# Attention's weights times values as plain float32, two heads side by side on the array's columns

### Which function is being tuned?

```python
src_trans = (einsum('bsf,of->bso', ctx, W_src) + b_src) * mask[:, :, None]
src_key, src_val = split(src_trans, 2, axis=2)
scores = einsum('bthd,bshd->bhts', q, k) / sqrt(32)
scores = where(mask == 0, -inf, scores)
attn = softmax(scores, axis=-1)
tgt_update = einsum('bhts,bshd->bthd', attn, v).reshape(b, t, 256)
out = einsum('btf,of->bto', concatenate([tgt, tgt_update]), W_out) + b_out
```

### Which lines change?

A unit becomes two heads and one block of 128 keys. For each head `attend` is one plain float32 matmul with 64 columns (32 of V, 32 of ones); the first head's result goes to partitions 0 to 63 of the bank, the second's to 64 to 127, over four units. The exponentials and V are no longer split, the multiplication of V by the mask's column falls away, `finish` comes once in four units with four transposes of 128 partitions, and the division writes `u_buf` directly. The subtraction that gives `ctx_l` moves from VectorE to GpSimd in all batches.

```diff
 # scores (TensorE)
-                        k = 2 * u + i
-                        ins = engine.matmul(STP[n % 2][:, i, :], KS[0:98, z, h, 128 * k:128 * k + 128],
-                                            QS[0:98, z, h, :], start=True, stop=True)
+                        ins = engine.matmul(STP[n % 2][:, i, :], KS[0:98, z, 2 * a + i, 128 * k:128 * k + 128],
+                                            QS[0:98, z, 2 * a + i, :], start=True, stop=True)
 # attend (TensorE)
-                    for k in range(2):
-                        v = VB[:, b % 2, 2 * u + k, hh, :]
-                        if n in SPLIT:
-                            terms += [(v, EH[:, SPLIT[n] % NE, k, :]), (v, EL[:, n % NB, k, :])]
-                        else:
-                            terms.append((f32(v), EB[:, n % NB, k, :]))
-                    mms(P[3][0:66, :], terms, start=u == 0, stop=u == 1).then_inc(sem("av"), 1)
+                    for i in range(2):
+                        ins = engine.matmul(P[3][64 * i:64 * i + 64, :], VB[:, b % 2, k, hh + i, :],
+                                            EB[:, n % NB, i, :], start=k == 0, stop=k == 3)
+                    ins.then_inc(sem("av"), 1)
 # finish (TensorE)
-                    turns([(o[:, q, :], OS[0:66, w, 128 * q:128 * q + 128]) for q in range(4)], sem("o_t"))
+                    turns([(ps[:, 128 * q:128 * q + 128], OS[:, i % 2, 128 * q:128 * q + 128]) for q in range(4)],
+                          sem("o_t"))
 # ScalarE
-                elif kind == "weights":
...
-                        copy(EH[:, i % NE, :, :], EB[:, n % NB, :, :]).then_inc(sem("e_hi"), 1)
-                        copy(OS[0:66, (n // 2) % 2, :], P[3][0:66, :]).then_inc(sem("o_sb"), 1)
+                        copy(OS[:, i % 2, :], P[3][:, :]).then_inc(sem("o_sb"), 1)
 # VectorE: finish, of three operations two are left
-                    engine.tensor_tensor(TU[:, :, :], o[:, :, 0:32], r, ALU.mult).then_inc(sem("o_norm"), 1)
-                    engine.tensor_tensor(dst, o[:, :, 32:64], r, ALU.mult).then_inc(sem("o_norm"), 1)
+                    engine.tensor_tensor(dst, o[:, :, :, 0:HD], RU[:, :, :, :].to_broadcast([128, 4, 2, HD]),
+                                         ALU.mult).then_inc(sem("o_norm"), 1)
 # GpSimd
-                elif kind == "weights" and step[1] in SPLIT:
...
-                    engine.tensor_tensor(EL[:, n % NB, :, :], EB[:, n % NB, :, :], f32(EH[:, i % NE, :, :]),
-                                         ALU.subtract).then_inc(sem("e_lo"), 1)
+                    pool.wait_ge(sem("ctx_hi"), 4 * b + k + 1)
+                    engine.tensor_tensor(CL[:, k, :], CR[:, k, :], f32(CH[:, k, :]), ALU.subtract).then_inc(
+                        sem("ctx_lo"), 1)
```

More of the change, by code:

```diff
@@ L22 @@
 RSQRT_SEED = 0x5F3759DF
-WHOLE = 4
-NB, NE = 4, 2
+NB = 4
 NR = 3
@@ L32 @@
 N_LN1, N_LN2, N_GROWS, N_GATE = 24, 28, 18, 14
-def split_units():
-    return [n for n in range(NU) if n % 8 != WHOLE]
 TODO = [(b, e) for b in range(B) for e in range(E + 1)]
@@ L63, in pieces @@
                (5.5, [("stack", g, 3)] if g < 2 else [("bias_row", g), ("stack", g, 3)]),
-               (3, [("y", b, 0, j)]), (2, [("v", b, j)]), (2.75, [("cut_v", b, j)])]
+               (3, [("y", b, 0, j)]), (2, [("v", b, j)])]
         if j == 0:
@@ L95, in order @@
     for half in range(2):
-        out += [("v", 0, half), ("cut_v", 0, half)]
+        out.append(("v", 0, half))
         run(ln, 6)
@@ L101, in order @@
     for n in range(2):
-        out += [("scores", n), ("weights", n)]
+        out.append(("scores", n))
     out += [("k", 1), ("cut_q", 1), ("cut_k", 1), ("load_mask", 2), ("bias_row", 1), ("stack", 1, 0), ("stack", 1, 1),
@@ L154, in order @@
             out.append(("attend", n))
-            if n % 2:
+            if late:
+                out.append(late.pop(0))
+            if n % 4 == 3:
                 late.append(("finish", n))
[L157 to L160, removed]
             out.extend(slots[s + 0.75])
@@ L225 @@
     COUNT[_step] = _seen[_step[0]]
-SPLIT = {n: i for i, n in enumerate(split_units())}
 RING3 = [s for s in ORDER[:ORDER.index(("first_ends",))]
@@ L233 @@
          if s[0] in ("turn_x2", "turn_c", "store") or (s[0] == "gating" and s[2] == 0)]
-FB0 = [s for s in ORDER if s[0] in ("q", "v")]
 BANK = {s: i % 3 for i, s in enumerate(RING3)} | {s: i % 2 for i, s in enumerate(RING2)}
 BANK_BEFORE = dict(zip(RING3[3:], RING3)) | dict(zip(RING2[2:], RING2))
-FB0_BEFORE = dict(zip(FB0[1:], FB0))
 class Waiter:
@@ L257, in f32, with build @@
     return ap.bitcast(F32)
-def build(nc, x, ctxT, mask, maskc, WsT, bs_k, bs_v, WtT, bt, WoT, bo, gate, wg, wu, wd, ident, out):
+def build(nc, x, ctxT, mask, WsT, bs_k, bs_v, WtT, bt, WoT, bo, gate, wg, wu, wd, ident, out):
     cscr = nc.dram_tensor("combine_scratch", (B, E, S), F32, kind="Internal").ap()
@@ L306, in build @@
         QS, KS = s1("q_stack", [128, 2, 4, S], F32R), s1("k_stack", [128, 2, 4, S], F32R)
[L307 to L310, removed]
+        VB = s1("v_buf", [128, 2, 4, HEADS, 64])
+        EB = s1("e_buf", [128, NB, 2, S])
         UB = s1("u_buf", [128, 4, D])
-        BK, BT, MC = s1("bk", [128, 2]), s1("bt", [128, 2]), s1("mask_cols", [128, 4 * B])
-        OS = s1("o_sb", [97, 2, S])
-        MR = OS[96:97, :, :].bitcast(F32R)
+        BK, BT = s1("bk", [128, 2]), s1("bt", [128, 2])
+        OS = s1("o_sb", [128, 2, S])
+        MR = s1("mask_bias_rows", [97, 2, S], F32R)[96:97, :, :]
         MX = s1("mx", [128, 2, 4, 4])
@@ L318, in build @@
         VE1 = s1("ve1", [128, 4])
-        TU, RU = s1("tu", [128, 4, HD]), s1("ru", [128, 4, 1])
+        RU = s1("ru", [128, 4, 2, 1])
         GW = s1("gate_sb", [E, D])
@@ L380, in bank_free @@
             if kind == "finish":
-                return sem("o_norm"), 3 * COUNT[s]
+                return sem("o_norm"), 2 * COUNT[s]
             if kind == "grows":
@@ L390, in bank_free @@
             return sem("o_add"), COUNT[s]
-        def split_done(n):
-            return sem("e_lo"), SPLIT[n] + 1
         def stacked(g, h):
@@ L398, in scores_done @@
         def scores_done(g, h):
-            return sem("s_t"), COUNT["scores", 8 * g + 2 * h + 1]
+            return sem("s_t"), COUNT["scores", 8 * g + 4 * (h // 2) + 3]
         def x_loaded(b):
@@ L421, in tok_of @@
             return slice(128 * (2 * half + n), 128 * (2 * half + n) + 128)
-        SMALL = 16 * 6
+        SMALL = 16 * 5
         LN1, LN2 = N_LN1, N_LN2
@@ L461, in sync_program @@
                     load_mask(engine, 0)
-                    for dst, src in ((BT, bt), (BK, bs_k), (MC, maskc), (BV, rows(bs_v, D)), (BO, rows(bo, D)),
+                    for dst, src in ((BT, bt), (BK, bs_k), (BV, rows(bs_v, D)), (BO, rows(bo, D)),
                                      (GW, gate)):
@@ L509, in sync_program @@
                     sp.wait_ge(sem("k_lo"), NG)
-                    sp.wait_ge(sem("v_lo"), 4 * B)
+                    sp.wait_ge(sem("v_f"), 2 * B)
                     sp.wait_ge(sem("k"), NG)
@@ L634, in tensor_program @@
                     n = step[1]
-                    g, h, u = n // 8, n // 2 % 4, n % 2
+                    g, a, k = n // 8, n // 4 % 2, n % 4
                     z = g % 2
-                    pe.wait_ge(*stacked(g, h))
+                    pe.wait_ge(*stacked(g, 2 * a))
+                    pe.wait_ge(*stacked(g, 2 * a + 1))
                     pe.wait_ge(*row_loaded(g))
-                    pe.wait_ge(*nm_loaded(g, h // 2))
+                    pe.wait_ge(*nm_loaded(g, a))
                     if n >= 2:
@@ L648, in tensor_program @@
                     n = step[1]
-                    g, h, u = n // 8, n // 2 % 4, n % 2
-                    b, hh = g // 2, 4 * (g % 2) + h
-                    pe.wait_ge(sem("v_lo"), 4 * (b + 1))
-                    if n in SPLIT:
-                        pe.wait_ge(*split_done(n))
-                    else:
[L655 to L658, removed]
@@ L659, in tensor_program @@
-                    for k in range(2):
-                        v = VB[:, b % 2, 2 * u + k, hh, :]
-                        if n in SPLIT:
-                            terms += [(v, EH[:, SPLIT[n] % NE, k, :]), (v, EL[:, n % NB, k, :])]
-                        else:
-                            terms.append((f32(v), EB[:, n % NB, k, :]))
-                    mms(P[3][0:66, :], terms, start=u == 0, stop=u == 1).then_inc(sem("av"), 1)
-                elif kind == "finish":
[L667 to L670, removed]
-                    turns([(o[:, q, :], OS[0:66, w, 128 * q:128 * q + 128]) for q in range(4)], sem("o_t"))
+                    g, a, k = n // 8, n // 4 % 2, n % 4
@@ new lines, in tensor_program @@
+                    b, hh = g // 2, 4 * (g % 2) + 2 * a
+                    pe.wait_ge(sem("v_f"), 2 * (b + 1))
+                    pe.wait_ge(sem("exp"), n + 1)
+                    if k == 0 and n >= 4:
+                        pe.wait_ge(sem("o_sb"), n // 4)
```

(92 more changed lines are left out.)

### What did one profiled run look like?

How to read it: one execution, slowest core, us unless ns; L and a number is a source line. 1 busy time by engine, 2 the same in 40 slices (tenths; PEclk the granted TensorE clock), 3 DMA queues, 4 the chain that set the end, 5 groups by cost and what they waited for, 6 DMA issues and landing times.

```text
span 1221.1 us, 15405 instructions
## 1 busy us (share of the span) xinstructions
PE 1125.1 (92%) x5394; PEld 873.4 (72%) x5394; DVE 800.8 (66%) x1664; ACT 558.6 (46%) x819; POOL 378.9 (31%) x236
## 2 busy tenths in 40 slices
PE   4688998989889998988899999999999999999997
PEld 3456676756666676755677888888888888888886
DVE  7687878787787867677585565655646556565453
ACT  3256667566657656777244333223323333232322
POOL 6246566666656566676133000000000000000000
PEclk9799999999999999998798999999999999999999
DMA  6242323132321311231142221212212122121220
GB/s 213 71 110 56 100 49 100 45 113 53 89 77 49 100 45 43 55 86 52 54 140 64 94 63 50 79 29 88 69 45 78 35 79 78 45 78 35 76 74 25
DMA packets 67263, 88.04 MB, mean 72 GB/s; under 512 B 12449, under 2 KB 32689, under 8 KB 67185
## 3 DMA queue, kind: packets, MB, share of 16 engines
q1 hardware_dynamic: 66384, 85.73, 24.5%
q10 hardware_dynamic: 800, 1.31, 0.3%
HBM read 57.12 MB, written 4.46 MB: 50 GB/s over the span
## 4 chain that ended last, share of the span: by engine, by line
PE 75%; DVE 13%; ACT 5%; issue 3%; SPq 1%; POOL 1%; DMA 1%; ACTq 0%; DVEq 0%
PE ps L552 35%; PE pst L552 29%; PE ps L558 4%; PE ps L625 3%; PE pst L644 3%; DVE ctx_l L970 2%; DVE mx L1033 2%; ACT e_h L742 2%; DVE rs_a L910 1%; POOL e_l L1226 1%; DVE o_sb L959 1%; ACT e_buf L742 1%; SPq L499 1%; ACT o_sb L742 1%; DVE qb L1176 1%
## 5 line engine op out<-in xcount | busy, mean ns | idle before, releaser
L1226 POOL TENSOR_TENSOR e_l<-e_buf,e_h 128x1024 fp32r<-128x1024 f32 x112 | 267.2, 2391 | 160.8 <-ACT e_h L742 160.0
L742 ACT ACTIVATE hh<-qb 128x512 fp32r<-128x512 f32 x136 | 86.0, 632 | 302.6 <-DVE qb L1176 290.4
L552 PE MATMUL pst<-hh,weights 128*128 128x512 f32 x544 | 197.4, 404 | 0.0
L552 PE MATMUL ps<-x_h,weights 128*128 128x512 f32 x544 | 184.7, 400 | 0.8 <-issue 0.8
L552 PE MATMUL pst<-x_h,weights 128*128 128x512 f32 x544 | 183.9, 399 | 0.0
L742 ACT ACTIVATE e_buf<-pst 128x1024 f32<-128x1024 f32 x128 | 130.6, 1020 | 103.3 <-PE pst L644 102.6
L1033 DVE TENSOR_REDUCE mx<-ps 128x1 f32<-128x512 f32 x256 | 163.3, 681 | 16.6 <-PE ps L625 16.3
L1178 DVE TENSOR_TENSOR hl<-qb,hh 128x512 fp32r<-128x512 f32 x136 | 94.3, 693 | 94.9 <-ACT hh L742 94.9
L552 PEld LDWEIGHTS ps<-x_h,weights 128*128 128x128 f32 x544 | 104.0, 191 | 26.2 <-issue 1.0
L742 ACT ACTIVATE e_h<-e_buf 128x1024 fp32r<-128x1024 f32 x112 | 117.7, 1051 | 8.4 <-PE ps L552 7.5
L552 PEld LDWEIGHTS pst<-x_h,weights 128*128 128x128 f32 x544 | 103.3, 190 | 24.9
(11 more groups left out here) (153 smaller groups left out, 1946.2 us busy)
## 6 DMA issues: line engine op xcount, KB each, us to landing
cb<-combine_scratch SPq DMA_DIRECT2D x128, 256.0 KB, 3.3
q_stack<-q_h SPq DMA_DIRECT2D x128, 64.0 KB, 2.0
k_stack<-k_h SPq DMA_DIRECT2D x128, 64.0 KB, 2.0
ctx_raw<-in_ctxT SPq DMA_DIRECT2D x7, 1024.0 KB, 5.3
x<-in_x SPq DMA_DIRECT2D x8, 512.0 KB, 4.3
q_stack<-q_l SPq DMA_DIRECT2D x64, 64.0 KB, 2.0
k_stack<-k_l SPq DMA_DIRECT2D x64, 64.0 KB, 2.0
out_x<-ob SPq DMA_DIRECT2D x16, 256.0 KB, 2.2
```

Of the source, the lines that this page charges most:

```text
L552: ins = engine.matmul(dst, lhsT, rhs, start=start and n == 0, stop=stop and n == len(terms) - 1)
L742: return engine.activation(dst, src, func, **kw)
L1226: engine.tensor_tensor(EL[:, n % NB, :, :], EB[:, n % NB, :, :], f32(EH[:, i % NE, :, :]), ALU.subtract).then_inc(sem("e_lo"), 1)
```

### What were the times without the change?

| | |
|---|---|
| median of 3 runs | 1227.02 us (1223.99 to 1228.51) |
| profiled execution, its own time | 1222.86 us, span 1221.1 us, mean granted clock 0.96 |
| first and last start of an exponential | 47.8 us, 576.3 us |
| busy: PE, DVE, ACT, POOL | 1125.1, 800.8, 558.6, 378.9 us |
| `e_h` on ACT | 112 of 1051 ns, 117.7 us |
| `e_l` on POOL | 112 of 2391 ns, 267.2 us |
| `attend`, split: records of `e_h`, `e_l` on PE | 224 of 434 ns and 224 of 415 ns |
| `attend`, plain: records of `e_buf` on PE | 64 of 592 ns (two for each of 32 matmuls) |
| `o_sb` copies on ACT | 60 between 100 and 660 us, 588 ns each |

### What was expected?

TensorE was taken to bound the attention, busy 90 of every 100 us. Middle case 1227 + 32 - 6 - 35 + 5 = 1223 us; some weight for full overlap (about 1168 us) gave 1216 us, range 1163 to 1275.

### Did it help?

New time over old: 0.9689, so faster.

| | before | after |
|---|---|---|
| median | 1227.76 us (1223.99 to 1230.09, 4 runs) | 1189.45 us (1187.67 to 1190.12, 4 runs) |
| profiled execution | span 1221.1 us, clock 0.960 | span 1185.9 us, clock 0.977 |

The ratio is 0.9689, 95% interval 0.9661 to 0.9716: 38 us, 3.1% faster. The forecast of 1216 us had the direction, and its range held the time, but the change was forecast at 11 or 12 us and is more than three times that.

The account below looks back on a forecast made before the run.

Parts of the forecast that it names:

- Where the kernel is bound, and that the split's work leaves it: Attention, roughly 530 us: TensorE bound, busy 90 of every 100 us; exponentials' splits leave ScalarE and GpSimd.
- 35 of some 53 us of TensorE's idle time: Attention: expected to vanish as the splits leave ScalarE and GpSimd and ctx_l leaves VectorE; -35 us.
- Its hint: VectorE: ctx_l's 1497 ns, against 693 ns for a like subtraction in the second phase, hints VectorE was being slowed.
- The cost of the products: Attention units on TensorE: 132 us before; after, 164 us in the middle case (+32), 109 with full overlap (-23).
- three records in a row: Middle case, attention units: only first head's second record overlaps second head's first; 1.28 us a unit, 164 us (+32).
- the 132 us before: Attention products before the change: 112 split units at 0.94 us and 16 plain at 1.71 us, 105 + 27.
- changing the array's layout: TensorE in the attention: 256 layout changes cost about 5 us.
- The shorter finish: Attention's finish: half the transposes save about 6 us at most.
- The other side, 1278 us, heads that do not overlap at all: Attention units: heads run one after the other, about 1278 us; no own chance given, slower overall 0.33.
- +87: Attention products if the heads run one after the other: 128 x 1.71 = 219 us against 132.

### Why the direction was right and the size wrong

The main cause of the measured 38 us: the work that the split of the exponentials gave to GpSimd and ScalarE is gone. With that work and its wait put back beside the new products, the kernel took 1224.71 us, 0.999 of the kernel before (0.9964 to 1.0015). ScalarE's copies alone cost 0.1 us; GpSimd's subtractions alone, in a lighter form and with no product waiting for them, cost 16.8. These do harm through VectorE, whose small operations with two inputs in SBUF stand until GpSimd's subtraction is over (0.16 us becomes 1.9 to 2.3), so that what stands behind them reaches TensorE late: row maxima in that run (TensorE waited 30.2 us for them, 19.6 in the changed kernel), and in the kernel before `ut_l`, the low part of the attention's transposed result, for which TensorE waited 26.9 us, and 1.2 in the changed kernel. Two of these stalls of the kernel before, in the chain of work that ended last (start us, us, what):

```profile
357.34 2.31 DVE rs_a L910
...
360.16 0.69 DVE ut_l L1054
360.90 2.56 PE ps L552 x12
...
391.13 3.66 DVE ctx_l L970 x2
394.79 0.61 DVE ut_l L1054
395.53 1.09 PE ps L558 x4
```

In the first a small `rs_a` was held up. In the second two `ctx_l` stand in front of `ut_l`, slow as well (2.79 and 0.94 us), and those left VectorE by the change itself: five stalls of this kind make 14.2 of the 26.9 us, five of the first kind 12.1. What moving `ctx_l` is worth alone was not measured, as no run leaves it on VectorE. That the split's work is not quite all is also seen where it was put back: TensorE was idle 88.8 us, 7.2 less than in the kernel before, and busy 9.3 us longer.

By rising loss, the runs on the changed kernel stand in the order of VectorE's added busy time:

| put back or added | VectorE busy, more us | loss us |
|---|---|---|
| ScalarE's copies | 1.1 | 0.1 |
| 36 filling operations on VectorE | 16.8 | 6.4 |
| GpSimd's subtractions | 32.1 | 16.8 |
| both, the products wait | 40.2 | 35.3 |
| both, the products do not wait | 68.4 | 58.1 |

The order agrees with that cause; it is no measure of it, since the moments at which the operations meet also differ, and the chains of waits with them. The kernel before does not fit into it: VectorE is busy 107.5 us longer there than in the changed kernel, with more work of its own, for a loss of 38 us.

Point by point:

- **Where the kernel is bound, and that the split's work leaves it: right.** The forecast had 35 of some 53 us of TensorE's idle time vanish; 30.5 us did, over the whole run (96.0 to 65.5). Its hint, that VectorE was being slowed (a subtraction of 1497 ns against 693 in the phase without GpSimd's), is the mechanism that the runs show on other small operations of VectorE.
- **The cost of the products: the term that was mis-sized.** The forecast took three records in a row for the two heads, 1.28 us a unit, +32 us over the 132 us before, and 5 us for changing the array's layout, which no row had shown, together +37. The four records run as two pairs, 1.01 us, but the products beside a unit pay 0.19 us, so a unit costs 1.20 us: 128 x 1.20 = 154 us. The products before had taken 136 us and not 132: over all split units at full clock the mean is 0.97 us from start to start, 0.94 was one of them. So the term is some +17 us, less than half of what was forecast. With the heads made to run one after the other the kernel took 1233.72 us, 44.3 more and 1.0065 of the kernel before (1.0036 to 1.0093): without the sharing the change would have been no gain. By the Trainium skill (TensorE: Matmul & The Clock Gate, Part 3, The mechanism), separate tiles compute concurrently, and here two records start together; its order of matmuls can't be held against the trace, which does not tell which record is which head's.
- **A term that was left out: what a stall does to TensorE's clock.** The forecast put it at nothing. The products cost some 17 us more, and yet PE's busy time fell by 4.7. In the kernel before, a stretch at half the clock begins at or just behind the end of each of the nine stalls for `ut_l` between 190 and 470 us (2.4 to 2.9 us each); in the changed kernel there are four stalls there, for row maxima (2.4 to 3.6 us), and four such stretches. In all stretches at a granted 0.50 together TensorE was busy 88.8 us in the kernel before and 49.6 in the changed one. An estimate: at full clock that work would have taken half, so 19.6 us came back. Counted at full clock, all of TensorE's work grew by 14.9 us (1080.7 to 1095.6), close to the 17, and 14.9 less 19.6 is the measured -4.7. With the same TensorE instructions, the run with the split's work put back is busy 14.0 us longer than the changed kernel, at a granted 0.959 against 0.977. The rows below show one such place in the kernel before.
- **The shorter finish: 6 us forecast, about none.** 64 x 0.25 = 16.0 us became 32 x 0.49 = 15.7: half as many, of twice the width.
- **The other side, 1278 us, heads that do not overlap at all:** the right thing to watch, but that kernel measured 1233.72. Its products cost what was forecast: counted at full clock, TensorE's work grew by 85 us over the kernel before, where +87 stood in the sum. But 43.5 us of idle time went and not 35 (96.0 to 52.5), the clock gave back an estimated 25.7 us (37.4 us of busy time at 0.50 instead of 88.8), and the products beside its units paid nothing.

The half clock, in the kernel before, at the second of the two stalls above: windows (stretch, us, busy time of each engine, clock, DMA, GB/s) and TensorE's timeline:

```profile
395.50:398.90 3.40, 3.37 (x13) 2.60 (x14) 3.40 (x5) 1.95 (x3) 1.90 (x1) 0.50 0.33 80
...
395.53 1.09 PE L558 MATMUL ps<-ident_sb,xn 128*128 128x128 f32 x4 [2.85 <-DVE ut_l L1054]
...
396.84 0.63 PE L552 MATMUL ps<-e_l,v_buf 128*66 128x512 f32 x1
397.27 0.63 PE L552 MATMUL ps<-e_h,v_buf 128*66 128x512 f32 x1
397.70 0.63 PE L552 MATMUL ps<-e_l,v_buf 128*66 128x512 f32 x1
```

TensorE had stood 2.85 us for `ut_l`; then the granted clock is 0.50, the lower of the two levels, and products follow each other by 0.43 us instead of the 0.23 at full clock. So this stall was paid for twice.

Left open: how the 35.3 us of the split's work divide between VectorE's hold-up and TensorE's wait for the chain of exponential, copy and subtraction. The copies alone and the lighter subtractions alone add up to 16.9 us. In the run with the wait, 23.8 us of TensorE's idle time ended with a subtraction; in the run without it those were gone and VectorE's hold-ups were more and longer.

### What carries over to other kernels?

Before costing a GpSimd operation as free because GpSimd has slack, look on VectorE for operations of a few elements whose mean is several times their median: their durations match GpSimd's, and what stands behind them in VectorE's queue reaches TensorE late. Two narrow float32 products on separate column halves cost little more here than one (1.01 against 0.855 us), but the full-width matmuls beside them paid 0.19 us, which they did not beside products padded to the full width. When idle time of TensorE is to go, add to the sum what its clock gives back: here some 20 us beside 30.5 us of idle time.

### What was not expected of the hardware?

- Two plain float32 products of 64 columns on separate halves of the columns took 1.01 us, against 1.71 one after the other; the matmuls before and behind lost 0.09 and 0.10 us.
- A VectorE operation of 128x4 with two inputs in SBUF lasted as long as the GpSimd subtraction beside it: 1.90 us against 1.89, and 0.16 with GpSimd quiet, while a row maximum read from PSUM kept 683 ns. By the Trainium skill (SBUF — State Buffer, Who interferes with whom), a VectorE instruction with two SBUF inputs contends with a GpSimd instruction that reads SBUF, and the port pair that they share is an exclusive lock; the trace agrees.
- Taking away a wait made the kernel 22.8 us slower: TensorE no longer stood for GpSimd's subtraction, but it stood longer for VectorE.
